# A graph attention layer and an eight-expert feed-forward layer on one core: the one-hots, the counting and the first row gathers of the routing rearranged

## The chip, the cores and the metric

The kernel runs on one core of one Trainium2 chip. The metric is the device time of one execution in microseconds, and each time is given as the median of several runs. The kernel has four parts, one after the other, and all engines meet at the end of each.

## The reference, cut to what matters

There are 6250 nodes of 256 features and 100,000 edges sorted by destination. The graph layer normalises the nodes, projects them, takes a softmax over each node's incoming edges in eight heads, sums the messages, adds the input, applies elu and a second normalisation. Then comes the part in which the change lies:

```python
logits = x @ gate_w + gate_b                 # [6250, 8]
probs = softmax(logits); idx = argmax(probs); prb = probs[idx]
pos = (cumsum(one_hot(idx)) * one_hot(idx)).sum(-1) - 1
kept = pos < C                               # C = 977 rows per expert
buf[idx, pos] = x where kept
hmid = relu(buf @ w1[e] + b1[e])             # 256 -> 1024
ybuf = hmid @ w2[e] + b2[e]                  # 1024 -> 256
out = x + ybuf[idx, min(pos, C - 1)] * prb * kept
```

## The kernel before, in words

**The four parts.** Part one normalises and projects the nodes and writes a schedule of the edges. Part two is the message passing: 74 steps with twelve indirect gathers each, issued by GpSimd at line 599. Part three, the routing part (opened at line 985), finishes the graph layer and works out which token goes to which expert row. Part four (opened at line 1407) runs the experts. Each part is a block with one program per engine. At its end every engine runs a DRAIN, and then all of them meet; the trace puts these instructions on the line that opens the next enclosing scope (153, 495, 985, 1407 for the ends of parts one to four).

**The routing part.** The nodes lie in 49 tiles of 128. First the averages, elu and statistics run pair by pair; meanwhile GpSimd adds a bias to 49 tiles (line 1120) and has nothing else to do after that. Then TensorE turns the tiles and multiplies them with the gate weights; the logits of all tiles stand in one bank of 128 x 392 (49 tiles x 8 experts). From there on:

- VectorE scales the logits and adds the bias (lines 1351 to 1354), takes the maximum and subtracts it; ScalarE takes the exponential (line 1175); VectorE sums, marks the first maximum of each row, and at line 1361 writes the reciprocal of the sum, the probability, into column 256 of `xn1`.
- ScalarE writes the normalised rows into columns 0 to 255 of `xn1` (line 1169), five tiles ahead of the exponential and 44 behind it. SyncE stores `xn1` in seven pieces of 900 KB into the row table `rows_d` in memory (line 1092), each behind its tiles and the first also behind the probability. Seven earlier stores (line 1086) filled the other columns. At the end SyncE waits for all fourteen.
- TensorE counts the marks with a triangular and an all-ones matrix in fp32 (lines 1224, 1225); VectorE scans over the tiles, and from position and expert it works out the slot in lines 1374 to 1383.
- VectorE writes one-hots of the low seven bits and of the upper bits of the slot (lines 1391, 1393), the upper one multiplied by tile number and by partition number (1396, 1398), in two halves of 25 and 24 tiles. TensorE multiplies them tile by tile (line 1231), which gives for each of 64 x 128 slots the token in it; four small operations turn this into the index table `ti` (lines 1401 to 1404).

The one-hots are laid out with the tile number outermost, so the compared values are repeated along the innermost dimension.

**The experts.** Sixteen tiles of up to 512 rows, two per expert. GpSimd gathers four times 128 rows from `rows_d` per tile through `ti` (line 1471) into one of four buffers `xe`, three tiles ahead, and later scatters four times into the output (line 1479). TensorE turns the rows (line 1501), VectorE copies the result (line 1556), TensorE multiplies with w1 (line 1511) and w2 (line 1522). Before its first copy VectorE waits for the biases b1 and b2, which SyncE loads as its first act in this block, since b2's place is in use before:

```python
sp.dma_start(b1s[:, :], b1).then_inc(s_b, 16)                  # line 1449
sp.dma_start(b2s[:, :], b2...to_broadcast([P, NX * D])).then_inc(s_b, 16)
...
sp.wait_ge(s_xe[0], 16 * MT)                                   # the first four gathers
sp.dma_start(out, rows_d[0:N, 0:D]).then_inc(s_oc, 16)         # line 1460
...
dve.memset(zero, 0.0).then_inc(m_z, 1)                         # VectorE, line 1545
dve.wait_ge(m_z, 1)
dve.wait_ge(s_b, 32)
```

The copy at line 1460 writes the first 256 columns of the row table to the output; the scatters come behind it.

Of the kernel before, what the change touches and what calls it, by code (L numbers as in the profile page):

```python
# [89 lines left out]
def build(nc, x, ed, dstp, W, att_s, att_d, bias, ln_s, ln_b, gate_w, gate_b, w1, b1, w2, b2, out):  # L90
# [30 lines left out]
    with ExitStack() as ctx:  # L121
# [857 lines left out]
        ti = etab[:, 0:NT]  # L979
        w1f = sb("w1f", [P, KD, F])  # L980
# [4 lines left out]
        with ExitStack() as c3:  # L985
# [31 lines left out]
            def small(i):  # L1017
# [4 lines left out]
            pos, fp, fe = (xf3[:, i * 512:i * 512 + NE].rearrange("p (t e) -> p t e", e=NX) for i in range(3))  # L1022
            o = 3 * 512
            oh_lo = xf3[:, o:o + NB * P // 2].bitcast(BF16).rearrange("p (t c) -> p t c", c=P)
            o += NB * P // 2
            oh_hi = xf3[:, o:o + NB * NT // 2].bitcast(BF16).rearrange("p (t c) -> p t c", c=NT)
            o += NB * NT // 2
            mvt = xf3[:, o:o + NB * NT].bitcast(BF16).rearrange("p (t i c) -> p t i c", i=2, c=NT)
            o += NB * NT
# [3 lines left out]
            lo_b = sb3("lo_b", [P, NB], BF16)  # L1033
            hi_b = sb3("hi_b", [P, NB], BF16)
            iota_b = sb3("iota_b", [P, P], BF16)
            tcol = sb3("tcol", [P, NB], BF16)
# [3 lines left out]
            mx, ssum, posf, ef, fsum, kept, slot, sfar = (sb3(f"tk{i}", [P, NB]) for i in range(8))  # L1040
# [18 lines left out]
            v_first, p_cum, v_lo, v_hi, p_map, v_prb, s_xst = (  # L1059
                sem3(n) for n in ("v_first", "p_cum", "v_lo", "v_hi", "p_map", "v_prb", "s_xst"))  # L1060
            MH = -(-NB // 2)
# [8 lines left out]
            def _(sp):  # L1070
# [11 lines left out]
                stores = 0  # L1082
                for t0 in range(0, NB, 8):
                    t1 = min(NB, t0 + 8)
                    sp.wait_ge(q_x1, -(-t1 // 2))
                    sp.dma_start(rows_d[t0 * P:t1 * P, 0:D].rearrange("(t p) d -> p t d", p=P), acc_t[:, t0:t1, 0:D]).then_inc(s_xst, 16)
                    stores += 1
                sp.wait_ge(v_prb, 1)
                for t0 in range(0, NB, GT):
# [4 lines left out]
                    stores += 1  # L1094
                sp.wait_ge(s_xst, 16 * stores)

            @block.gpsimd
            def _(pool):
# [7 lines left out]
                pool.iota(iota_b[:, :], [[1, P]], base=0, channel_multiplier=0,  # L1106
                          allow_small_or_imprecise_dtypes=True).then_inc(c_const, 1)
                pool.iota(pcol[:, :], [[0, 1]], base=0, channel_multiplier=1,
                          allow_small_or_imprecise_dtypes=True).then_inc(c_const, 1)
                pool.wait_ge(c_const, 7)  # L1110
# [3 lines left out]

# [507 lines left out]
```

## Time and profile before

| what | us |
|---|---|
| median of 3 runs | 1931.66 (1930.48 to 1931.77) |
| the profiled execution, its own time | 1917.07 |
| its span, first to last instruction | 1915.2 |
| TensorE busy | 1452.0 (76%) |
| VectorE busy | 1247.7 (65%) |
| ScalarE busy | 923.7 (48%) |
| GpSimd busy | 1037.8 (54%) |

The rows below are of the profiled execution. PE is TensorE, PEld its weight loads, DVE VectorE, ACT ScalarE, POOL GpSimd, SP SyncE; a q behind the name is that engine's sequencer. Times count from the first instruction. "idle before" is what an engine waited before an operation, with the work that released it. PEclk is the granted share of TensorE's full clock of 2.4 GHz. A DMA share of 1 means that the 16 DMA engines were busy throughout. The landing time of a DMA counts from its issue to its semaphore.

### The profile page before, as it was taken

What the parts mean: (1) busy time and instruction counts of PE and PEld (TensorE: products, weight loads), DVE (VectorE), ACT (ScalarE), POOL (GpSimd) and SP (SyncE); (2) the same over time, 40 slices, a digit from 0 to 9 for tenths busy, and PEclk for the clock granted to TensorE, in tenths of its full rate; (3) what the DMA queues carried; (4) which work ended last, traced back from release to release, by engine and by line L of the source; (5) the groups of instructions that cost most, each with busy time, mean ns of one, the idle gap of its engine ahead of it and who ended that gap; (6) DMA issues with size and microseconds to landing.
All of it is one profiled execution on the core that took longest, in us unless ns stands there. A gap on an engine that the chain in (4) does not pass through costs nothing. (4 is left out here: it accounts for less than half of the span.)

```text
span 1915.2 us, 41977 instructions
## 1 busy us (share of the span) xinstructions
PE 1452.0 (76%) x10627; PEld 1063.3 (56%) x10627; DVE 1247.7 (65%) x4099; ACT 923.7 (48%) x2743; POOL 1037.8 (54%) x1117
## 2 busy tenths in 40 slices
PE   5737777777777777776776775676937999999997
PEld 4525555555555555555555554442934667666665
DVE  7437777777777777777777775679872445445435
ACT  3655566665666666565666554514651221121121
POOL 1477777777777777777777776234002432332211
PEclk9858788887888878888888887788558999999999
DMA  6444444444444444444444459641476632233300
GB/s 197 121 110 111 111 110 110 110 110 109 109 110 110 109 109 109 110 110 110 110 108 111 108 102 82 60 136 49 111 157 215 176 96 64 80 99 87 100 6 7
DMA packets 163779, 203.30 MB, mean 106 GB/s; under 512 B 80901, under 2 KB 127584, under 8 KB 163500
## 3 DMA queue, kind: packets, MB, share of 16 engines
q0 software_dynamic: 52032, 142.65, 30.8%
q1 hardware_dynamic: 111020, 58.84, 11.8%
q14 instruction: 129, 1.06, 0.2%
q8 instruction: 22, 0.36, 0.1%
q10 hardware_dynamic: 576, 0.39, 0.1%
HBM read 177.07 MB, written 33.90 MB: 110 GB/s over the span
## 5 line engine op out<-in xcount | busy, mean ns | idle before, releaser
L599 POOL DMA_INDIRECT G<-table,ei x888 | 850.8, 958 | 294.0 <-issue 230.4
L736 PE MATMUL bank<-G,oh 128*128 128x264 f32 x1776 | 605.9, 491 | 159.2 <-DVE G L935 155.1
L736 PEld LDWEIGHTS bank<-G,oh 128*128 128x128 f32 x1776 | 399.6, 242 | 257.6 <-issue 171.7
L963 DVE TENSOR_TENSOR acc<-acc,bank 128x264 f32 x444 | 189.1, 426 | 168.2 <-PE bank L736 137.1
L935 DVE TENSOR_TENSOR G<-G,bank 128x1024 f32<-128x1024 f32 x222 | 269.0, 1212 | 0.4 <-ACT bank L620 0.4
L1538 ACT ACTIVATE G<-bank,b1s 128x465 f32<-128x465 f32 (+1 forms) x128 | 85.6, 669 | 380.3 <-PE bank L1511 380.3
L649 ACT ACTIVATE dist<-iota_n,drel 128x128 bf16<-128x128 f32 x740 | 223.6, 387 | 0.0
L1479 POOL DMA_INDIRECT out<-ohT,etab x64 | 67.5, 1055 | 282.8 <-DVE ohT L1591 270.9
L616 ACT COPY scm<-G 128x96 f32<-128x96 f32 x74 | 26.8, 362 | 309.1 <-DMA G<-table,ei 305.1
L1471 POOL DMA_INDIRECT acc<-rows_d,etab x64 | 64.9, 1013 | 182.5 <-POOLq L985 129.6
L633 ACT COPY ohT<-bank 128x768 bf16<-128x768 bf16 x148 | 110.7, 799 | 53.3 <-PE bank L705 52.5
L694 PE MATMUL bank<-ident,scm 128*96 128x128 f32 x74 | 22.8, 308 | 145.7 <-ACT scm L616 95.1
L1556 DVE COPY oh<-bank 128x512 f32<-128x512 f32 x32 | 20.7, 686 | 165.3 <-PE bank L1501 165.2
L685 PE MATMUL bank<-dmb,ohT 128*128 128x16 bf16 x2664 | 78.4, 169 | 54.8 <-DVE dmb L871 49.8
L685 PEld LDWEIGHTS bank<-dmb,ohT 128*128 128x128 bf16 x2664 | 71.7, 96 | 84.8 <-DVE dmb L871 58.3
L1522 PE MATMUL bank<-acc,G 128*128 128x256 f32 (+1 forms) x512 | 112.6, 381 | 1.4 <-ACT G L1538 1.0
L1522 PE MATMUL bank<-w2f,G 128*128 128x256 f32 (+1 forms) x512 | 112.6, 381 | 0.6 <-ACT G L1538 0.3
L1511 PE MATMUL bank<-oh,w1f 128*128 128x512 f32 (+1 forms) x256 | 108.5, 582 | 0.8 <-DVE oh L1556 0.8
L663 ACT CAST oh<-ohT 128x1536 f32<-128x1536 bf16 x74 | 107.7, 1456 | 0.0
L694 PEld LDWEIGHTS bank<-ident,scm 128*96 128x96 f32 x74 | 9.7, 132 | 174.2 <-issue 174.2
L1511 PE MATMUL bank<-oh,acc 128*128 128x512 f32 (+1 forms) x256 | 106.2, 572 | 0.0
L1522 PEld LDWEIGHTS bank<-acc,G 128*128 128x128 f32 (+1 forms) x512 | 94.1, 185 | 18.9 <-issue 2.0
(249 smaller groups left out, 2498.1 us busy)
## 6 DMA issues: line engine op xcount, KB each, us to landing
G<-table,ei POOLq DMA_INDIRECT x888
acc<-in_L_ffn_w SPq DMA_DIRECT2D x8, 1024.0 KB, 7.5
ei<-in_ed SPq DMA_DIRECT2D x420, 4.0 KB
table<-hrow SPq DMA_DIRECT2D x49, 132.0 KB, 1.8
rows_d<-G SPq DMA_DIRECT2D x7, 899.5 KB, 11.0
out<-rows_d SPq DMA_DIRECT2D x1, 6250.0 KB
rows_d<-acc SPq DMA_DIRECT2D x6, 1024.0 KB, 8.0
G<-in_x SPq DMA_DIRECT2D x6, 896.0 KB, 11.0
```

The costliest lines, as they stand in the source:

```text
L599: pool.indirect_dma_start(G[:, r, j * ROW:(j + 1) * ROW], None, table, bass.IndirectOffsetOnAxis(ei[:, r, j, 0:1], 0)).then_inc(s_g[r], 16)
L633: act.copy(ohTb[:, r % 2, half * NH:(half + 1) * NH, :].rearrange("p j e -> p (j e)"), bOHb[half]).then_inc(a_oh, 1)
L649: o = act.activation(dist[:, i, :], iota_n[:, :], ACT.Abs, scale=-1.0, bias=drel[:, r % 2, NJ - NA + i:NJ - NA + i + 1])
L663: act.copy(oh[:, r % 2], ohb[:, r % 2]).then_inc(a_f32, 1)
L685: mm = pe.matmul(bDE[:, j * 16:j * 16 + 16], ohTb[:, r % 2, j, :], dmb[:, r % 2, i, j // SUB, :], start=(i == 0), stop=(i == 2))
L736: mm = pe.matmul(bAG[u % 2][:, 0:ROW], oh[:, r % 2, j, :], G[:, r, j * ROW:(j + 1) * ROW], start=(s == 0), stop=(s == SUB - 1))
L935: dve.tensor_tensor(g[:, :, 0:HC], g[:, :, 0:HC], e.unsqueeze(2).to_broadcast([P, WJ * HEADS, HC]), ALU.mult).then_inc(d_msg, 1)
L963: dve.tensor_tensor(a, a, bAG[u % 2][:, 0:ROW], ALU.add).then_inc(d_acc, 1)
L1479: pool.indirect_dma_start(out, bass.IndirectOffsetOnAxis(ti[0:pm, MT * t + m:MT * t + m + 1], 0), yo[r % 2][0:pm, m, :], None, bounds_chec ...
L1511: mm = pe.matmul(bank[2 + c % 4][:, 0:used[r % 2]], w1s[r // 2][:, k, c * P:(c + 1) * P], xT[r % 2][:, k, 0:used[r % 2]], start=(k == 0), ...
L1522: mm = pe.matmul(bank[6 + m % 2][0:pm, 0:D], h1[r % 2][:, c, m * P:m * P + pm], w2s[r // 2][:, c, :], start=(c == 0), stop=(c == FC - 1))
L1538: act.activation(h1[r % 2][:, c, 0:used[r % 2]], bank[2 + c % 4][:, 0:used[r % 2]], ACT.Relu, bias=b1s[:, bass.ds(e * FC + c, 1)]).then_in ...
```

## The change

**One-hots.** They are laid out with the tile number innermost, 26 and 24 tiles per half, and compared with a pattern `count_c` of 128 x 26 bf16 in which each value stands 26 times. GpSimd writes this pattern once the last averages are through. TensorE reads weights and moving columns with a stride of 26 elements.

**Counting.** Marks, triangle and ones are bf16, and GpSimd makes the bf16 copies.

**Slot.** The expert's offset less a large constant is added to the position of every column, masked, and summed once per row.

**Order.** The bias sum of the logits stands ahead of the wait for the last logits.

**Gathers.** GpSimd waits in the routing part for the index table and all fourteen stores, and issues the four gathers of the first tile there. The first two count on a semaphore of their own; TensorE turns the first half of the first tile behind those two.

```diff
+        CH = SL // 2
+        MT = CH // P
+        EARLY = MT // 2
+        s_xe = [sem(f"s_xe{i}") for i in range(4)]
+        s_xe00 = sem("s_xe00")
...
-            oh_lo = xf3[:, o:o + NB * P // 2].bitcast(BF16).rearrange("p (t c) -> p t c", c=P)
+            oh_lo = xf3[:, o:o + HT * P].bitcast(BF16).rearrange("p (h c t) -> p h c t", h=2, t=HT)
...
-            mvt = xf3[:, o:o + NB * NT].bitcast(BF16).rearrange("p (t i c) -> p t i c", i=2, c=NT)
+            mvt = xf3[:, o:o + 2 * HT * NT].bitcast(BF16).rearrange("p (h i c t) -> p h i c t", h=2, i=2, t=HT)
...
+            count_c = xf3[:, o:o + HT * P // 2].bitcast(BF16).rearrange("p (c t) -> p c t", t=HT)
...
+            first_b = sb3("first_b", [P, NB, NX], BF16)
+            tri_b = sb3("tri_b", [P, P], BF16)
+            ones_b = sb3("ones_b", [P, P], BF16)
...
-                pool.iota(e8[:, :], [[1, NX]], base=0, channel_multiplier=0,
+                pool.memset(ones_b[:, :], 1.0).then_inc(c_const, 1)
+                pool.iota(e8[:, :], [[SL, NX]], base=-FAR, channel_multiplier=0,
                           allow_small_or_imprecise_dtypes=True).then_inc(c_const, 1)
-                pool.iota(tcol[:, :], [[1, NB]], base=1, channel_multiplier=0,
+                pool.iota(tcol[:, :], [[1, 2 * HT]], base=1, channel_multiplier=0,
...
-                pool.iota(iota_b[:, :], [[1, P]], base=0, channel_multiplier=0,
...
+                pool.wait_ge(c_const, 10)
+                pool.tensor_copy(tri_b[:, :], tri[:, :]).then_inc(c_const, 1)
...
+                pool.wait_ge(r_v, NG)
+                pool.iota(count_c, [[1, P], [0, HT]], base=0, channel_multiplier=0,
+                          allow_small_or_imprecise_dtypes=True).then_inc(c_const, 1)
+                pool.wait_ge(v_ti, 1)
+                pool.wait_ge(s_xst, 16 * NSTORE)
+                for m in range(MT):
+                    pool.indirect_dma_start(xe[0][:, m, :], None, rows_d, bass.IndirectOffsetOnAxis(ti[:, m:m + 1], 0),
+                                            bounds_check=NB * P - 1, oob_is_err=False).then_inc(s_xe00 if m < EARLY else s_xe[0], 16)
...
                 pe.wait_ge(v_first, 1)
-                pe.matmul(bank[4][:, 0:NE], tri[:, :], first.rearrange("p t e -> p (t e)"), start=True, stop=True)
-                pe.matmul(bank[5][:, 0:NE], ones[:, :], first.rearrange("p t e -> p (t e)"), start=True,
+                pe.matmul(bank[4][:, 0:NE], tri_b[:, :], first_b[:, :, :].rearrange("p t e -> p (t e)"), start=True, stop=True)
+                pe.matmul(bank[5][:, 0:NE], ones_b[:, :], first_b[:, :, :].rearrange("p t e -> p (t e)"), start=True,
                           stop=True).then_inc(p_cum, 1)
-                for h in range(2):
-                    pe.wait_ge(v_lo, h + 1)
+                for h, (t0, t1, _) in enumerate(halves):
                     pe.wait_ge(v_hi, h + 1)
-                    for t in range(h * MH, min(NB, (h + 1) * MH)):
-                        mm = pe.matmul(bank[6][:, 0:2 * NT], oh_lo[:, t, :], mvt[:, t].rearrange("p i c -> p (i c)"),
+                    for t in range(t0, t1):
+                        mm = pe.matmul(bank[6][:, 0:2 * NT], oh_lo[:, h, :, t - t0], mvt[:, h, :, :, t - t0].rearrange("p i c -> p (i c)"),
                                        start=(t == 0), stop=(t == NB - 1))
                 mm.then_inc(p_map, 1)
...
-                dve.wait_ge(s_par, 32)
-                dve.wait_ge(w_l, NG)
...
-                chained(dve.tensor_tensor(L, bank[4][:, 0:NE].rearrange("p (t e) -> p t e", e=NX), over_e(rs), ALU.mult), False)
+                dve.wait_ge(s_par, 32)
                 chained(dve.tensor_tensor(tot, over_e(nmr), over_t(cs), ALU.mult))
+                chained(dve.tensor_tensor(tot, tot, over_t(gb), ALU.add))
+                dve.wait_ge(w_l, NG)
+                chained(dve.tensor_tensor(L, bank[4][:, 0:NE].rearrange("p (t e) -> p t e", e=NX), over_e(rs), ALU.mult))
                 chained(dve.tensor_tensor(L, L, tot, ALU.add))
-                chained(dve.tensor_tensor(L, L, over_t(gb), ALU.add))
...
-                chained(dve.tensor_tensor(first, eq, used, ALU.is_gt))
-                dve.wait_ge(c_const, 9)
-                dve.tensor_scalar(first[:, NB - 1, :], first[:, NB - 1, :], vcol[:, 0:1], None, ALU.mult).then_inc(v_first, 1)
+                dve.wait_ge(c_const, 13)
+                chained(dve.tensor_tensor(first_b[:, :, :], eq, used, ALU.is_gt))
+                dve.tensor_scalar(first_b[:, NB - 1, :], first_b[:, NB - 1, :], vcol[:, 0:1], None, ALU.mult).then_inc(v_first, 1)
...
-                chained(dve.tensor_tensor(fp, pos, first, ALU.mult), False)
-                chained(dve.tensor_tensor(fe, first, e8[:, :].unsqueeze(1).to_broadcast([P, NB, NX]), ALU.mult))
-                chained(dve.tensor_reduce(posf[:, :], fp, AX_X, ALU.add), False)
-                chained(dve.tensor_reduce(ef[:, :], fe, AX_X, ALU.add), False)
-                chained(dve.tensor_reduce(fsum[:, :], first, AX_X, ALU.add))
-                chained(dve.scalar_tensor_tensor(kept[:, :], posf[:, :], float(CAP), fsum[:, :], ALU.is_lt, ALU.mult), False)
-                chained(dve.scalar_tensor_tensor(slot[:, :], ef[:, :], float(SL), posf[:, :], ALU.mult, ALU.add))
-
-                chained(dve.scalar_tensor_tensor(sfar[:, :], slot[:, :], -float(FAR), kept[:, :], ALU.add, ALU.mult))
+                dve.wait_ge(v_first, 1)
+                chained(dve.scalar_tensor_tensor(kept, pos, float(CAP), first_b[:, :, :], ALU.is_lt, ALU.mult), False)
+                chained(dve.tensor_tensor(spot, pos, e8[:, :].unsqueeze(1).to_broadcast([P, NB, NX]), ALU.add))
+                chained(dve.tensor_tensor(spot, spot, kept, ALU.mult))
+                chained(dve.tensor_reduce(sfar[:, :], spot, AX_X, ALU.add))
                 chained(dve.tensor_scalar(sidx[:, :], sfar[:, :], float(FAR), None, ALU.add))
...
-                for h in range(2):
-                    t0, t1 = h * MH, min(NB, (h + 1) * MH)
-                    k = t1 - t0
-                    chained(dve.tensor_tensor(oh_hi[:, t0:t1, :], iota_b[:, 0:NT].unsqueeze(1).to_broadcast([P, k, NT]),
-                                              hi_b[:, t0:t1].unsqueeze(2).to_broadcast([P, k, NT]), ALU.is_equal), False)
-                    dve.tensor_tensor(oh_lo[:, t0:t1, :], iota_b[:, :].unsqueeze(1).to_broadcast([P, k, P]),
-                                      lo_b[:, t0:t1].unsqueeze(2).to_broadcast([P, k, P]), ALU.is_equal).then_inc(v_lo, 1)
-                    dve.wait_ge(v_, link[0])
-                    chained(dve.tensor_tensor(mvt[:, t0:t1, 0, :], oh_hi[:, t0:t1, :],
-                                              tcol[:, t0:t1].unsqueeze(2).to_broadcast([P, k, NT]), ALU.mult), False)
-                    chained(dve.tensor_scalar(mvt[:, t0:t1, 1, :], oh_hi[:, t0:t1, :], pcol[:, 0:1], None, ALU.mult))
+                chained(dve.tensor_copy(lo_b[:, 0:NB], lo_i[:, :]), False)
+                chained(dve.tensor_copy(hi_b[:, 0:NB], hi_i[:, :]))
+                for h, (t0, t1, k) in enumerate(halves):
+                    chained(dve.tensor_tensor(oh_hi[:, h, :, 0:k], count_c[:, 0:NT, 0:k],
+                                              hi_b[:, t0:t0 + k].unsqueeze(1).to_broadcast([P, NT, k]), ALU.is_equal), False)
+                    chained(dve.tensor_tensor(oh_lo[:, h, :, 0:k], count_c[:, :, 0:k],
+                                              lo_b[:, t0:t0 + k].unsqueeze(1).to_broadcast([P, P, k]), ALU.is_equal))
+                    chained(dve.tensor_tensor(mvt[:, h, 0, :, 0:k], oh_hi[:, h, :, 0:k],
+                                              tcol[:, t0:t0 + k].unsqueeze(1).to_broadcast([P, NT, k]), ALU.mult), False)
+                    chained(dve.tensor_scalar(mvt[:, h, 1, :, 0:k], oh_hi[:, h, :, 0:k], pcol[:, 0:1], None, ALU.mult))
...
+                dve.engine_nop().then_inc(v_ti, 1)
...
-                sp.wait_ge(s_xe[0], 16 * MT)
+                sp.wait_ge(s_xe[0], 16 * (MT - EARLY))
                 sp.dma_start(out, rows_d[0:N, 0:D]).then_inc(s_oc, 16)
...
-                    if s < NI:
+                    if 0 < s < NI:
...
-                    pe.wait_ge(s_xe[r], 16 * MT * (n + 1))
                     for half in range(2):
+                        if half == 0 and isinstance(t, int) and t == 0:
+                            pe.wait_ge(s_xe00, 16 * EARLY)
+                        elif half == 0 or (isinstance(t, int) and t == 0):
+                            arrived(pe, t, r, n)
...
-                    dve.wait_ge(s_xe[r], 16 * MT * (n + 1))
```

## Rows read from the trace of the kernel before

**Rows 1.** Chain that ended last: shares by engine, then pieces (start us, us, what).

```profile
PE 23%; DVE 1%; issue 0%; ACT 0%; DMA 0%; POOL 0%; ACTq 0%; DVEq 0%; POOLq 0%
...
1446.20 3.40 DMA acc<-rows_d,etab
1452.40 16.22 PE bank L1511 x32
```

**Rows 2.** End of the routing block, line 985: ns min/median/max, first and last start.

```profile
L985 POOLq DRAIN  x1: 8207/8207/8207, 1304.5 to 1304.5; - x1
...
L985 SPq COMPARE_BRANCH  x1: 38/38/38, 1441.1 to 1441.1; - x1
L985 SPq DRAIN  x1: 7/7/7, 1441.2 to 1441.2; - x1
```

**Rows 3.** SyncE's waits, 1420 to 1445: us in total, times, longest.

```profile
SPq L985 <- DMA rows_d<-G: 15.8, 1, 15.8
```

**Rows 4.** Stores of the row table, line 1092: issues, then landing.

```profile
L1092 SPq DMA_DIRECT2D rows_d<-G x7: 359/359/360, 1405.0 to 1424.8; - x7
...
DMA to landing us min/median/max: 6.3/11.0/16.2
```

**Rows 5.** Stretches: length, busy by engine, PEclk, DMA share, GB/s.

```profile
1430.00:1435.00 5.00, 1.63 (x16) 1.66 (x17) 3.17 (x3) 0.00 (x0) 0.00 (x0) 0.80 1.05 180
...
1438.00:1440.00 2.00, 0.00 (x0) 0.00 (x0) 0.00 (x0) 0.00 (x0) 0.00 (x0) 0.96 0.00 0
```

**Rows 6.** VectorE and TensorE in the routing, in time: start us, us, operation [idle before].

```profile
1410.71 0.57 DVE L1368 COPY ohT<-bank 128x392 f32<-128x392 f32 x1 [3.07 <-PE bank L1225]
...
1419.73 3.48 DVE L1393 TENSOR_TENSOR x_sb<-iota_b,lo_b 128x3200 bf16<-128x3200 bf16 x1
...
1433.37 2.72 PE L1231 MATMUL bank<-x_sb 128*128 128x128 bf16 x24 [4.44 <-DVEq L1399]
1436.78 0.22 DVE L1404 TENSOR_TENSOR etab<-idf,bank 128x64 int32<-128x64 f32 x1
```

**Rows 7.** ScalarE, the exponential of the routing.

```profile
1402.67 0.53 ACT L1175 ACTIVATE oh<-oh 128x392 f32<-128x392 f32 x1 [0.68 <-DVE oh L1356]
```

**Rows 8.** GpSimd iotas at the block's start, and VectorE beside its additions.

```profile
1272.16 0.17 POOL L1104 IOTA tcol<- 128x49 bf16 x1
1272.29 0.24 POOL L1106 IOTA iota_b<- 128x128 bf16 x1
...
1305.26 7.41 DVE L1248 TENSOR_TENSOR mean<-st 128x24 f32<-128x24 f32 x1
```

**Rows 9.** GpSimd, first and fourth row gather.

```profile
1442.23 1.05 POOL L1471 DMA_INDIRECT acc<-rows_d,etab  x1 [129.62 <-POOLq L985]
...
1446.20 0.99 POOL L1471 DMA_INDIRECT acc<-rows_d,etab  x1 [0.30 <-issue]
```

**Rows 10.** DRAINs behind GpSimd's DMAs: message passing (three rows), end of the kernel.

```profile
1214.60 0.95 POOL L599 DMA_INDIRECT G<-table,ei  x1 [0.30 <-issue]
...
1232.61 0.36 ACT L616 COPY scm<-G 128x96 f32<-128x96 f32 x1 [8.01 <-DMA G<-table,ei]
...
L495 POOLq DRAIN  x1: 25353/25353/25353, 1209.2 to 1209.2; - x1
...
L1407 POOLq DRAIN  x1: 3322/3322/3322, 1911.7 to 1911.7; - x1
```

**Rows 11.** The bias load (issue; KB and us to landing) and VectorE's first two copies.

```profile
1441.86 0.42 SPq L1450 DMA_DIRECT2D x_sb<-in_L_ffn_b  x1
...
x_sb<-in_L_ffn_b SPq DMA_DIRECT2D x1, 1024.0 KB, 4.9
...
1450.90 1.45 DVE L1556 COPY oh<-bank 128x512 f32<-128x512 f32 x2 [8.23 <-PE bank L1501]
```

**Rows 12.** Stretch in which TensorE's clock rises (columns as in group 5).

```profile
1449.00:1452.00 3.00, 1.97 (x8) 1.57 (x8) 1.04 (x2) 0.00 (x0) 2.39 (x3) 0.50 0.77 157
...
1456.00:1457.00 1.00, 1.00 (x3) 0.48 (x2) 0.00 (x0) 0.69 (x1) 0.69 (x2) 0.55 0.86 183
```

More of the change, by code:

```diff
@@ L979, in build @@
         ti = etab[:, 0:NT]
+        CH = SL // 2
+        MT = CH // P
+        FETCH = 3
+        EARLY = MT // 2
+        oe = KD * F + FC * D
+        xe = [acc[:, oe + i * MT * XR:oe + (i + 1) * MT * XR].rearrange("p (m d) -> p m d", m=MT) for i in range(4)]
+        assert oe + 4 * MT * XR <= NB * ROW
+        s_xe = [sem(f"s_xe{i}") for i in range(4)]
+        s_xe00 = sem("s_xe00")
         w1f = sb("w1f", [P, KD, F])
@@ L1032, in build @@
             hi_i = sb3("hi_i", [P, NB], I32)
[L1033 to L1036, printed above, removed]
+            lo_b = sb3("lo_b", [P, 2 * HT], BF16)
+            hi_b = sb3("hi_b", [P, 2 * HT], BF16)
+            tcol = sb3("tcol", [P, 2 * HT], BF16)
+            first_b = sb3("first_b", [P, NB, NX], BF16)
+            tri_b = sb3("tri_b", [P, P], BF16)
+            ones_b = sb3("ones_b", [P, P], BF16)
             pcol = sb3("pcol", [P, 1])
@@ L1039, in build @@
             idf = sb3("idf", [P, NT])
-            mx, ssum, posf, ef, fsum, kept, slot, sfar = (sb3(f"tk{i}", [P, NB]) for i in range(8))
+            mx, ssum, sfar = (sb3(f"tk{i}", [P, NB]) for i in range(3))
             acc_t = acc[:, :].rearrange("p (t g) -> p t g", g=ROW)
@@ L1058, in build @@
             s_xr = [sem3(f"s_xr{i}") for i in range(-(-NB // GT))]
-            v_first, p_cum, v_lo, v_hi, p_map, v_prb, s_xst = (
-                sem3(n) for n in ("v_first", "p_cum", "v_lo", "v_hi", "p_map", "v_prb", "s_xst"))
-            MH = -(-NB // 2)
+            v_first, p_cum, v_ti, v_hi, p_map, v_prb, s_xst = (
+                sem3(n) for n in ("v_first", "p_cum", "v_ti", "v_hi", "p_map", "v_prb", "s_xst"))
+            NSTORE = -(-NB // 8) + -(-NB // GT)
             v_nmr, v_dl = sem3("v_nmr"), sem3("v_dl")
@@ L1081, in _ @@
                 sp.dma_start(w2f[:, :, :], w2[0].rearrange("(c p) d -> p c d", p=P)).then_inc(s_wt[0], 16)
-                stores = 0
                 for t0 in range(0, NB, 8):
@@ L1093, in _ @@
                                  xn1[:, t0:t1, :]).then_inc(s_xst, 16)
-                    stores += 1
-                sp.wait_ge(s_xst, 16 * stores)
+                sp.wait_ge(s_xst, 16 * NSTORE)
             @block.gpsimd
@@ L1191, in _ @@
                 pe.wait_ge(s_par, 32)
-                pe.wait_ge(c_const, 9)
+                pe.wait_ge(c_const, 12)
                 for k in range(KD):
@@ L1416, in build @@
             assert 0 < last_m <= P
-            FETCH = 3
             def rows(r, m):
@@ L1425, in build @@
             w2s = [w2f[:, :, :], acc[:, o:o + FC * D].rearrange("p (c d) -> p c d", c=FC)]
-            o += FC * D
-            xe = [acc[:, o + i * MT * XR:o + (i + 1) * MT * XR].rearrange("p (m d) -> p m d", m=MT) for i in range(4)]
-            assert o + 4 * MT * XR <= NB * ROW and MT * NI == NT
+            assert MT * NI == NT
             h1 = [G[:, 2 * i:2 * i + 2, :].rearrange("p a b -> p (a b)")[:, 0:FC * CH].rearrange("p (c n) -> p c n", c=FC)
@@ L1440, in build @@
             s_oc = sem4("s_oc")
-            s_xe = [sem4(f"s_xe{i}") for i in range(4)]
             s_out = [sem4(f"s_out{i}") for i in range(4)]
@@ L1445, in build, with arrived @@
             block = c4.enter_context(nc.Block())
+            def arrived(eng, t, r, n):
+                if isinstance(t, int) and t == 0:
+                    eng.wait_ge(s_xe00, 16 * EARLY)
+                eng.wait_ge(s_xe[r], 16 * (MT * (n + 1) - (EARLY if r == 0 else 0)))
             @block.sync
```

26 lines of the change are left out of this document (14 added, 12 removed).

## The prediction

> **What bounds the kernel now.** I read the chain of waits first. TensorE is 23% of it, and it is all of the chain's time from 1452.40 us, the first expert matmul, to the tail; before that stand the evacuating copies, the transposes and the landing of the fourth row gather [rows 1]. So the change is worth what it moves that first matmul; behind it the expert part only shifts.
>
> What holds the gathers? They are in the next block, and all engines meet at a block's end. The rows of line 985 show when each came there: GpSimd had been through since 1312.7, SyncE came at 1441.1 [rows 2]. SyncE's own waits say why: 15.8 us for the stores of the row table [rows 3]. The seven stores are issued from 1405.0 to 1424.8 and the last lands 16.2 us after its issue, at 1441.0 [rows 4]. Late in that stretch the DMA engines are still full (share 1.05), and after 1438 nothing is left to move [rows 5]: a saturated stream, whose end moves only with its start. VectorE has the token map at 1437.0 [rows 6], 4.0 us before the stores land. The routing arithmetic has slack; the stores have none.
>
> **The arithmetic.** Of the six VectorE operations between the last logits and the exponential, 0.57 us each by a copy of the same 392 elements [rows 6], two move in front of the wait for the logits. The exponential waits 0.68 us for VectorE today [rows 7]; all of that goes, and 0.7 us is also the most that can go, its function table being loaded then. The reciprocal, which is what releases the first store, and the ScalarE normalisations follow, so the store stream starts 0.7 us earlier and lands at 1440.3. This is the only part of the arithmetic that reaches the path.
>
> The counting matmuls keep VectorE waiting 3.07 us [rows 6]; in bf16 they save between nothing and nearly all of it, I take half, 1.5. Eight steps from position to slot become four, about 0.9 us less. The one-hots, 12,800 elements per partition at today's 1.1 ns [rows 6], are 14 us; the new layout may save nothing or much of it. So without any gain from the one-hots the map is ready at 1437.0 - 0.7 - 1.5 - 0.9 = 1433.9. The map matmuls now read weights and moving columns with a stride, which no row shows. The last 24 take 2.72 us today [rows 6]; they could take more than three times that before they passed 1440.3. That landing is the cover for all of these savings and for the stride; without it they would count in full. On the path I cost them at nothing.
>
> **The counting pattern on GpSimd.** It is 128 x 26 bf16 elements, written after the last averages. By the iotas of 49 and 128 elements, 0.17 and 0.24 us [rows 8], it lasts an estimated 3.1 us. The danger is VectorE: a statistics operation on 24 elements took 7.41 us while GpSimd added rows, and ended within 0.1 us of GpSimd's last addition [rows 2, 8]. The next such operation falls into the iota, and TensorE behind it takes its pace from VectorE at that point. So the cost is at most 3.1 us; a gain is excluded, since nothing is removed there. The row is of a GpSimd operation that reads its operands; the iota only writes, so I take 0. The Trainium skill (SBUF — State Buffer, "SBUF: two separate sides") says that a Vector operation with two SBUF inputs contends only with a GpSimd operation that reads SBUF; by its rule the sum is the one below, by the held row up to 3.1 us more.
>
> **The gathers.** GpSimd waits for map and stores, then issues four gathers inside the routing block. Today the first starts at 1442.23, which is 1.2 us after the stores have landed; in the change it follows the wait directly, by 0.3 us (the gap between two gathers [rows 9]) to 1.2. I take 0.8: 1441.1. That is only 1.1 us earlier than now, since the same stores gate it. The fourth starts 3.97 us later, ends on GpSimd at 1446.1 and lands 3.4 us after its start, at 1448.5 [rows 1, 9].
>
> What is queued behind them? The block's end. GpSimd is now the last to reach it, through a DRAIN, and two rows price a DRAIN behind GpSimd's own DMAs. After the message passing the last gather ended on GpSimd at 1215.55, ScalarE had its data at 1232.6, and the DRAIN ended at 1234.6: 19 us after the engine, 2.0 after the data. At the kernel's end it lasted 3.32 us although the code waits for all scatters before it [rows 10]. With additions pending it ended with them [rows 2]. So it waits for the transfers and some 2 to 3.3 us more. I take 2.0, from the row that is also a gather into SBUF: 1450.5. The ends are 1446.1, if it waits for the engine alone, and 1451.8.
>
> Then the cover that goes. SyncE issues the expert biases first in the next block, the large one 0.7 us after its own drain, and that takes 4.9 us to land [rows 2, 11]. VectorE waits for both before its first copy. Today they are there at 1446.8, 4.1 us ahead of that copy at 1450.90, hidden by the gathers. In the change the gathers have landed before the block begins, and the load stands alone: issued at 1451.2, landed at 1456.1. TensorE's eight transposes fit in between. The two copies take 1.45 us [rows 11], and the first expert matmul starts at 1457.6.
>
> **The sum.** Stores 1440.3, first gather 1441.1, fourth landed 1448.5, DRAIN 1450.5, biases 1456.1, copies 1457.6; against 1452.40 that is +5.2 us. TensorE's clock: from 1449 on it is granted 0.50 (1.2 GHz), and it rises at the end of the stretch 1456 to 1457 [rows 12], so about 4.5 us of expert matmuls run at half pace. If the transposes raise it before the first matmul, up to 2.3 us come back; if it rises 7.3 us after the first matmul, as it does now after the first transpose, 1.4 us are lost; I take 0. SyncE's copy of the table to the output goes out some 2 us later than now, behind the bias load, and the gathers of the second tile from about 1451.5; TensorE needs those after 16.2 us of matmuls [rows 1], so nothing is added. The profiled execution, 1917.07 us for a span of 1915.2, becomes 1922.3. The median of the runs shown is 14.6 us longer and is shifted alike: 1931.66 + 5.2 = 1936.9, about 1937. Its own range, with gather start, drain, clock and a bias load that shares the DMA engines with the table copy, is 1933.5 to 1940.
>
> **The rivals.** Not slower: the DRAIN covers only GpSimd's own work. For it speaks that SyncE's DRAIN takes 7 ns [rows 2]; against it both rows behind DMAs. It would end at 1446.1, the biases would land at 1451.7 and the first matmul start at 1453.2: +0.8 us, 1932.5, no change that can be told. It decides at the block's end: with a DRAIN that ends before 1449.2 the loss stays under 0.2%, which is about what a measurement of this kernel can tell from no change (3.9 us). The Trainium skill (VectorE: DVE Perf Modes, "The DRAIN you can't avoid") calls the DRAINs around a program a constant of about 12 ns on all engines; by that rule this rival is the outcome, and GpSimd's 25.35 us and 3.32 us disagree.
>
> A second: the DRAIN waits, but the biases land before the transposes are done. Those then end at about 1453, a copy and the matmul follow at 1454: +1.6 us, 1933.3. For it speaks only that the DMA engines are empty at that moment.
>
> A third: nothing that is added costs anything. The first half's transposes run while the third and fourth gather land, of the 2.8 us between landing and first matmul [rows 1] some 1.8 follow the landing at 1448.5, and the first matmul starts at 1450.3: -2.1 us, 1929.6. Even this is within 0.2%: the gathers are "issued in the routing part", but only 1.1 us earlier, and in that sense the change doesn't do what it says.
>
> A fourth: the iota holds VectorE as well; then up to +8.3 us, 1940.0.
>
> **The numbers.** The forecast has 0.60, the first rival 0.18, the second, third and fourth 0.06 each; 0.04 is for a gain whose place I don't see. A part of the forecast, 0.04, lies under 3.9 us. So faster 0.04, same 0.18 + 0.06 + 0.06 + 0.04 = 0.34, slower 0.62. The range goes from the first rival with 1 us for its gather start and clock, 1931.5, to the upper end of the fourth with the same, 1940.8.
>
> **What the changed profile would show.** The last store landing near 1440.3, with VectorE's map ready well before; the first gather near 1441; at the block's end GpSimd last, with a DRAIN that ends after 1450; SyncE's bias loads behind it; VectorE's first copy released by the bias load and not by TensorE; the first expert matmul near 1457.6 and an unchanged length from there to the end. I am wrong if GpSimd's DRAIN ends with its fourth gather, or if the copies wait for TensorE.

## The result, and the profile after

The changed kernel takes 1939.63 us, the median of 6 runs (1936.50 to 1943.76), against 1930.81 us for the kernel before on the same chip (6 runs, 1926.12 to 1931.77). The ratio is 1.0049, with a 95% interval of 1.0039 to 1.0059: some 9.5 us slower by that ratio, with 8.8 us between the medians. The profiled execution took 1943.76 us for a span of 1942.1; it is the slowest of the six, 4.1 us above their median.

The chain that ended last, by engine, and its pieces around the first expert matmul (start us, us, what):

```profile
PE 22%; DVE 1%; issue 0%; ACT 0%; DMA 0%; POOL 0%; ACTq 0%; DVEq 0%; SPq 0%; POOLq 0%
...
1471.54 0.34 SPq L1464
1471.88 0.05 issue
1471.93 4.74 DMA x_sb<-in_L_ffn_b
...
1476.76 1.30 DVE oh L1574 x2
...
1478.10 17.02 PE bank L1529 x32
```

Where the landing of a gather stood [rows 1], there is now SyncE's issue of the biases and their landing. The first matmul starts at 1478.10. Line 994 is now the end of the routing block, line 1107 the stores and line 1144 the early gathers (ns min/median/max, first and last start us; then us from issue to landing):

```profile
L994 SPq COMPARE_BRANCH  x1: 38/38/38, 1462.3 to 1462.3; - x1
L994 SPq DRAIN  x1: 7/7/7, 1462.5 to 1462.5; - x1
L994 POOLq DRAIN  x1: 6787/6787/6787, 1464.5 to 1464.5; - x1
```

```profile
L1107 SPq DMA_DIRECT2D rows_d<-G x7: 359/359/360, 1422.1 to 1441.9; - x7
...
DMA to landing us min/median/max: 6.7/13.3/20.3
```

```profile
L1144 POOL DMA_INDIRECT acc<-rows_d,etab x4: 1006/1006/1092, 1463.2 to 1467.2; - x4
...
DMA to landing us min/median/max: 3.5/3.8/3.9
```

The stores have landed at 1462.3, where SyncE's wait for them ends. The first gather starts 0.9 us behind them, the fourth at 1467.2; it lands 3.9 us later, the longest of the four, at 1471.1. GpSimd's DRAIN ends at 1464.5 + 6.8 = 1471.3. In the kernel before, the first matmul stood 1452.40 - 1441.0 = 11.4 us behind the landing [rows 1, 4]; now it is 1478.1 - 1462.3 = 15.8 us.

ScalarE and VectorE, in time (start us, us, operation [idle before]): the exponential; the counting's result, the one-hots of the first half, the map, the first copies in the expert part.

```profile
1419.75 0.53 ACT L1200 ACTIVATE oh<-oh 128x392 f32<-128x392 f32 x1
```

```profile
1425.65 0.57 DVE L1391 COPY ohT<-bank 128x392 f32<-128x392 f32 x1 [0.93 <-PE bank L1250]
...
1432.92 1.89 DVE L1410 TENSOR_TENSOR x_sb<-x_sb,lo_b 128x3328 bf16<-128x3328 bf16 x1
...
1447.88 0.23 DVE L1417 TENSOR_SCALAR empt<-bank 128x64 f32<-128x64 f32 x1 [7.26 <-PE bank L1255]
...
1448.54 0.22 DVE L1420 TENSOR_TENSOR etab<-idf,bank 128x64 int32<-128x64 f32 x1
...
1476.76 1.29 DVE L1574 COPY oh<-bank 128x512 f32<-128x512 f32 x2 [4.01 <-DMA x_sb<-in_L_ffn_b]
```

The map is ready at 1448.8, which is 29.0 us behind the start of the exponential; before it was 34.3 us [rows 6, 7]. It then waits 13.5 us for the stores.

Behind the stores' landing the first matmul has thus lost 4.4 us, which is less than half of the loss. Most of what is left appears in a part in which not a line was changed, the message passing (line 599; ns min/median/max, first and last start us):

```profile
L599 POOL DMA_INDIRECT G<-table,ei x888: 952/957/1272, 88.7 to 1231.7; - x178
```

From the first of its 888 gathers to the last it is 1143.0 us. The kernel before was run and profiled again as the first experiment below; there the median gather takes 949 ns and the stretch 1133.4 us.

### The profile page after: what moved, and what is told of

Same layout as the page of the kernel before. It is cut to its first block and busy times, and to the rows that moved or that the text cites. A ratio compares the mean times of both kernels' runs of the same rounds, so it can differ in the third digit from the quotient of the medians.

```text
span 1942.1 us, 41981 instructions
## 1 busy us (share of the span) xinstructions
PE 1457.5 (75%) x10625; PEld 1065.8 (55%) x10625; DVE 1242.0 (64%) x4095; ACT 924.7 (48%) x2743; POOL 1052.2 (54%) x1121
## 5 line engine op out<-in xcount | busy, mean ns | idle before, releaser
L599 POOL DMA_INDIRECT G<-table,ei x888 | 859.4, 968 | 300.3 <-issue 232.2
L1540 PEld LDWEIGHTS bank<-w2f,G 128*128 128x128 f32 (+1 forms) x512 | 94.1, 185 | 17.5 <-issue 2.0
```

Of the source, the lines that this page charges most:

```text
L599: pool.indirect_dma_start(G[:, r, j * ROW:(j + 1) * ROW], None, table, bass.IndirectOffsetOnAxis(ei[:, r, j, 0:1], 0)).then_inc(s_g[r], 16)
L1540: mm = pe.matmul(bank[6 + m % 2][0:pm, 0:D], h1[r % 2][:, c, m * P:m * P + pm], w2s[r // 2][:, c, :], start=(c == 0), stop=(c == FC - 1))
```

## The experiments

Twelve kernels were run, each beside runs of the kernel before on its chip. First: where do the 9.5 us lie, in the early gathers, in the arithmetic, or in a longer store stream (40.2 us from first issue to landing, against 36.0 [rows 4])?

**The kernel before again**, without an edit.

> The kernel before once more, for its trace alone: how far do the seven stores of the row table (36.0 us from the first issue to the last landing in the trace of before, 40.1 in the trace of the changed kernel) vary between executions? If the stores' length is set by the program, 36 us again, within 1 us. If it varies from execution to execution, anything between 35 and 41.

It took 1929.52 us (the median of 20 runs beside it is 1926.96). Its stores were issued from 1413.6 to 1433.5 and the last landed 19.8 us later: 39.7 us from first issue to landing. So the stream can be this long without any change, and the 40.2 of the changed kernel says nothing of the change. In the twelve traces of these experiments the length goes with the chip: 38.6 to 39.7 us in the four from the chip of this run, 35.0 to 36.7 us in the eight from three other chips, and old and new arithmetic stand in both groups. The message passing of this execution:

```profile
L599 POOL DMA_INDIRECT G<-table,ei x888: 949/949/1267, 89.6 to 1223.0; - x178
```

**The arithmetic alone**: the changed kernel, with the first four gathers back in the expert part.

```diff
-                pool.wait_ge(v_ti, 1)
-                pool.wait_ge(s_xst, 16 * NSTORE)
-                for m in range(MT):
-                    pool.indirect_dma_start(xe[0][:, m, :], ...)
...
-                    if 0 < s < NI:
+                    if s < NI:
                         fetch(s, s % 4, s // 4)
```

> The change without its early gathers: one-hots, counting, slot and order as in the change, the four gathers back in the expert part. If the whole loss comes from the gathers' move (DRAIN and bias load), this is 0.7 us faster than before, ratio 0.9996, and the stores take 36 us. If the new arithmetic slows the stores (strided reads by TensorE, or VectorE's packed operations), they take 40 us here too and the ratio is about 1.0018 (+3.4 us).

1934.16 us, ratio 1.0036 (1.0022 to 1.0050). Neither expectation held; the stores took 38.6 us. Its first expert matmul stands 11.7 us behind the landing, as in the kernel before run again, so the routing gives no reason; the gathers of the message passing do:

```profile
L599 POOL DMA_INDIRECT G<-table,ei x888: 956/960/1270, 88.1 to 1226.9; - x178
```

**The early gathers alone**, with the old arithmetic: the edit is the rest of the change's diff.

> The kernel before with the early gathers alone. If the gathers' move makes the loss, the first expert matmul comes 15.9 us after the stores' landing as in the changed kernel (11.4 before), with some 0.8 us of clock: +5.3 us, ratio 1.0027; if it makes all of it, up to 1.0049. If the stores are slowed by the arithmetic, the stores take 36 us here.

1932.45 us, ratio 1.0028 (1.0019 to 1.0038), or 5.4 us, as expected. From its end of the block (line 994) and its chain:

```profile
L994 SPq COMPARE_BRANCH  x1: 38/38/38, 1450.2 to 1450.2; - x1
...
L994 POOLq DRAIN  x1: 6517/6517/6517, 1452.4 to 1452.4; - x1
```

```profile
1459.58 6.02 DMA x_sb<-in_L_ffn_b
...
1467.02 16.43 PE bank L1528 x32
```

The bias load lies bare on the chain, and the matmul starts 16.8 us behind the landing (1467.0 less 1450.2, where SyncE's wait for the stores ends). The message passing is as before: 949 ns. The stores took 39.4 us here, with the old arithmetic, so it is not the arithmetic that makes them long.

**The bias wait moved to its first use**, in the changed kernel.

```diff
-                sp.dma_start(b2s[:, :], b2...to_broadcast([P, NX * D])).then_inc(s_b, 16)
+                sp.dma_start(b2s[:, :], b2...to_broadcast([P, NX * D])).then_inc(s_b2, 16)
...
-                act.wait_ge(s_b, 32)
+                act.wait_ge(s_b, 16)
...
-                dve.wait_ge(s_b, 32)
...
                 def finish(t, r, n):
                     e = 2 * n + r // 2
+                    if isinstance(t, int) and t == 0:
+                        dve.wait_ge(s_b2, 16)
```

> The changed kernel, but VectorE waits for the large bias load only at its first use, behind the first matmuls, and ScalarE only for the small one. If the uncovered bias load is a term, the first expert matmul follows the eight transposes, about 2.9 us after the engines meet instead of 6.6: 3.7 us less than the changed kernel, ratio to before about 1.003. If the copies were held by something else, no gain: 1.0049.

1932.34 us, ratio 1.0026 (1.0017 to 1.0035). The load is off the chain, which now goes from the block's end through the transposes and one copy:

```profile
1467.98 1.96 PE bank L1520 x8
...
1469.95 0.70 DVE oh L1574
...
1470.70 16.73 PE bank L1530 x32
```

The matmul stands 11.8 us behind the landing, so what the early gathers lost is back: waiting for the bare bias load was the whole of it, and the DRAIN alone costs nothing on the path. But the kernel is still slower than the one before, and its gathers in the message passing have a median of 957 ns.

So a second cause was left, and it came with the new arithmetic. In the source of these kernels not a line of the message passing or of what runs ahead of it differs: the same gathers take longer in another program. What is different is what comes later, on GpSimd or on TensorE and VectorE.

**GpSimd's additions alone**, in the kernel before.

```diff
+                pool.memset(ones_b[:, :], 1.0).then_inc(c_const, 1)
...
+                pool.memset(lo_b[:, NB:2 * HT], 0.0).then_inc(c_const, 1)
+                pool.memset(hi_b[:, NB:2 * HT], 0.0).then_inc(c_const, 1)
...
+                pool.tensor_copy(tri_b[:, :], tri[:, :]).then_inc(c_const, 1)
...
+                pool.iota(count_c, [[1, P], [0, HT]], base=0, channel_multiplier=0,
+                          allow_small_or_imprecise_dtypes=True).then_inc(c_const, 1)
```

> The kernel before with what the change adds to GpSimd's part of the routing block (three memsets, the copy of the triangle to bf16, the 128x3328 bf16 iota), none of it used, and iota_b kept. Nothing ahead of the routing block differs by a byte, and GpSimd's program is 1003 instructions long, as in the kernel after, where the kernel before has 998. Theory G (what was added on GpSimd slows each of the 888 gathers of the message passing): the gathers' median rises from 946 to 949 ns to 957 to 960 ns, the message passing ends 7 to 9 us later, and the ratio is about 1.004. Theory X (it comes from the changed programs of TensorE or VectorE, or of their lengths): the gathers stay at 946 to 949 ns and the ratio is 1.000, within 0.001. The routing itself gains and loses nothing here in either, since the iota lies under work of VectorE and under the stores.

1930.16 us, ratio 1.0041 (1.0027 to 1.0055): GpSimd, though nothing uses what it adds.

```profile
L599 POOL DMA_INDIRECT G<-table,ei x888: 953/960/1267, 86.7 to 1226.7; - x178
```

**The arithmetic, with GpSimd's part as before**: VectorE makes the tables instead.

```diff
...
+                dve.memset(ones_b[:, :], 1.0)
+                dve.tensor_copy(tri_b[:, :], tri[:, :])
+                chained(dve.tensor_copy(count_c, iota_b[:, :].unsqueeze(2).to_broadcast([P, P, HT])))
```

> The new arithmetic without the early gathers, and with GpSimd's part of the routing block as it was before the change: VectorE makes the ones, the bf16 triangle and the count table, behind the reciprocal of the probabilities, where the stores cover it. Theory G: the gathers of the message passing are back at 946 to 949 ns, and the ratio falls from the 1.0036 of the arithmetic alone to 0.999 to 1.001. Theory X: they stay at 957 to 960 ns and the ratio at 1.003 to 1.004.

1922.49 us, ratio 1.0003 (0.9992 to 1.0013).

```profile
L599 POOL DMA_INDIRECT G<-table,ei x888: 946/946/1271, 84.9 to 1216.3; - x178
```

**The arithmetic without the copy**: the one operation of a kind that GpSimd's program did not have before.

```diff
-                pool.tensor_copy(tri_b[:, :], tri[:, :]).then_inc(c_const, 1)
+                pool.affine_select(out=tri_b[:, :], in_=ones_b[:, :], compare_op=ALU.is_ge, fill=0.0, base=0,
+                                   pattern=[[1, P]], channel_multiplier=-1).then_inc(c_const, 1)
```

> The new arithmetic without the early gathers, with the bf16 triangle made by a select from the bf16 ones, so that GpSimd does no copy between types (an operation that the kernel before has nowhere on GpSimd), while its program keeps its 1002 instructions. If within theory G it is that kind of operation that counts: gathers at 946 to 949 ns, ratio 0.999 to 1.001. If it is the number of GpSimd's instructions, the iota, or theory X: 957 to 960 ns and 1.003 to 1.004.

1922.88 us, ratio 0.9998 (0.9987 to 1.0009). The memsets, the long iota and the number of GpSimd's instructions are all still there; without the copy the gathers are back.

```profile
L599 POOL DMA_INDIRECT G<-table,ei x888: 946/948/1272, 86.5 to 1219.7; - x178
```

**One small copy**, in the kernel before, into a tile that nothing reads, first to bf16 (e8 in the second expectation) and then in fp32 alone:

```diff
+                pool.wait_ge(c_const, 8)
+                pool.tensor_copy(unused[:, :], tri[:, 0:1]).then_inc(c_const, 1)
```

> The kernel before with one instruction more: GpSimd copies one 128x1 column of the triangle from fp32 to bf16 into an unused tile, in the routing block, some 40 us after the last gather of the message passing is issued. Theory K (a GpSimd operation of a kind that the program has nowhere else makes each of its row gathers slower to issue, also those that run before it): the gathers' median is 952 to 960 ns, the message passing ends 7 to 9 us later, ratio about 1.004, though the copy itself takes some 0.1 us. Theory S (it is the work of the copy, 128x128, or the whole of the additions): 946 to 949 ns and a ratio of 1.000, within 0.001.

> The same with an fp32 tile, so that the copy changes no type. If within theory K any copy on GpSimd counts: as e8, 952 to 960 ns and about 1.004. If only one that changes the type does: 946 to 949 ns and 1.000.

To bf16: 1930.86 us, ratio 1.0044 (1.0030 to 1.0058). In fp32: 1931.89 us, ratio 1.0043 (1.0030 to 1.0056). One instruction of 0.19 us costs some 8 us. GpSimd's groups of the first (busy us, mean ns, idle before), then its gathers and those of the second:

```profile
L599 POOL DMA_INDIRECT G<-table,ei x888 | 859.7, 968 | 296.8 <-issue 228.2 <-PE bank L736 52.7 <-POOLq L153 15.8
...
L1117 POOL CAST unused<-tri 128x1 bf16<-128x1 f32 x1 | 0.2, 188 | 0.1
```

```profile
L599 POOL DMA_INDIRECT G<-table,ei x888: 953/960/1272, 88.7 to 1228.4; - x178
```

```profile
L599 POOL DMA_INDIRECT G<-table,ei x888: 953/960/1272, 90.0 to 1231.1; - x178
```

The same group in the kernel before, run again, has a mean of 958 ns:

```profile
L599 POOL DMA_INDIRECT G<-table,ei x888 | 851.0, 958 | 301.5 <-issue 232.5 <-PE bank L736 50.9 <-POOLq L153 18.1
```

Ten nanoseconds more on each of 888 gathers are 8.9 us. It is neither the amount of work nor the change of type. In time (start us, us), most gathers of the kernel with the copy take 0.96 us and now and then one takes 1.16. Such long ones stand in the kernel before as well, so it is the common gather that has grown; the first row is of the kernel before run again, the others are of the kernel with the copy to bf16:

```profile
505.18 0.95 POOL L599 DMA_INDIRECT G<-table,ei  x1 [0.30 <-issue]
...
506.49 1.16 POOL L599 DMA_INDIRECT G<-table,ei  x1 [0.30 <-issue]
507.94 0.96 POOL L599 DMA_INDIRECT G<-table,ei  x1 [0.30 <-PE bank L736]
509.21 0.96 POOL L599 DMA_INDIRECT G<-table,ei  x1 [0.30 <-issue]
```

The gathers of the expert part, which run behind the copy, have grown as much, from a mean of 1015 ns in the kernel before run again to 1025 with the copy to bf16; over all traces their median is 998 to 1002 ns without a copy and 1006 to 1010 with one:

```profile
L1471 POOL DMA_INDIRECT acc<-rows_d,etab x64 | 65.0, 1015 | 186.7 <-POOLq L985 133.5
...
L1474 POOL DMA_INDIRECT acc<-rows_d,etab x64 | 65.6, 1025 | 183.2 <-POOLq L985 128.9
```

**The changed kernel without the copy**, by the same select as above, and **the same with the bias wait moved**.

> The kernel after, with the bf16 triangle made by a select on GpSimd and no copy there. If the slower gathers came from the copy alone and add to the rest: gathers at 946 to 949 ns, the first expert matmul 15.8 to 16.8 us behind the stores' landing, and 1.0049 less the 0.0036 to 0.0041 that the copy cost in the arithmetic-only kernels, so a ratio of 1.001 to 1.003. If the early gathers were what made the kernel slow together with it: still above 1.004.

> The kernel after without the copy, and with VectorE waiting for the second bias load only where its first output needs it. If the two causes are all there is: gathers at 946 to 949 ns, the first expert matmul 11.5 to 12 us behind the landing, and a ratio of 0.999 to 1.0005 (the exponentials 0.7 us earlier, the clock some 0.9 us against it). If a third cause is left: above 1.001.

The first: 1928.60 us, ratio 1.0031 (1.0018 to 1.0044), just over the upper end of what was expected; its matmul stands 16.1 us behind the landing. The second: 1924.42 us, ratio 1.0002 (0.9992 to 1.0012). With both causes taken out nothing of the loss is left. Their chains:

```profile
1456.46 5.13 DMA x_sb<-in_L_ffn_b
...
1463.02 16.96 PE bank L1530 x32
```

```profile
1455.05 1.96 PE bank L1521 x8
...
1457.03 0.70 DVE oh L1575
...
1457.78 15.51 PE bank L1531 x32
```

**One kind of operation fewer on GpSimd**: can gathers be made faster than before in the same way?

```diff
-                pool.affine_select(out=ident[:, :], in_=ident[:, :], compare_op=ALU.not_equal, fill=1.0, base=0,
...
+                dve.tensor_scalar(ident[:, :], iota_n[:, :], pidx[:, 0:1], None, ALU.is_equal).then_inc(s_const, 1)
...
+                dve.tensor_scalar(tri[:, :], iota_n[:, :], pidx[:, 0:1], None, ALU.is_ge).then_inc(v_tri, 1)
```

> The kernel before with one kind of GpSimd operation fewer: its four selects (for the identity, the last row's mark, the triangle and the tail's mark) are comparisons of an iota with a partition number on VectorE, some 0.2 us each at the start of the program and of the routing block. If every kind of operation that GpSimd's program holds costs its row gathers something, as the copy did: gathers below 946 ns, by up to the copy's 10 ns, the message passing up to 9 us shorter, and a ratio down to 0.995, which would beat both kernels. If the copy is a case of its own: gathers at 946 to 949 ns and a ratio of 1.000, within 0.001.

1921.03 us, ratio 0.9991 (0.9980 to 1.0001), with gathers as before (the edit moves line 599 to 598). The selects cost nothing that can be told, and no version was found that beats the kernel before for certain.

```profile
L598 POOL DMA_INDIRECT G<-table,ei x888: 942/946/1269, 88.5 to 1220.5; - x178
```

All kernels side by side. "Stretch" is from the start of the first gather of line 599 to that of the last, "behind" the start of the first expert matmul behind the landing of the stores:

| kernel | copy on GpSimd | median gather, ns | stretch, us | behind, us | ratio |
|---|---|---|---|---|---|
| before (profile shown first) | no | 946 | 1129.4 | 11.4 | |
| before again | no | 949 | 1133.4 | 11.7 | |
| early gathers alone | no | 949 | 1134.4 | 16.8 | 1.0028 |
| arithmetic, GpSimd as before | no | 946 | 1131.4 | 11.6 | 1.0003 |
| arithmetic, no copy | no | 948 | 1133.2 | 11.5 | 0.9998 |
| changed, no copy | no | 946 | 1130.3 | 16.1 | 1.0031 |
| changed, no copy, bias wait late | no | 949 | 1133.4 | 12.0 | 1.0002 |
| no select | no | 946 | 1132.0 | 11.6 | 0.9991 |
| changed | yes | 957 | 1143.0 | 15.8 | 1.0049 |
| arithmetic alone | yes | 960 | 1138.8 | 11.7 | 1.0036 |
| changed, bias wait late | yes | 957 | 1138.5 | 11.8 | 1.0026 |
| GpSimd's additions alone | yes | 960 | 1140.0 | 11.9 | 1.0041 |
| one small copy, to bf16 | yes | 960 | 1139.7 | 11.6 | 1.0044 |
| one small copy, fp32 | yes | 960 | 1141.1 | 11.8 | 1.0043 |

The two groups do not overlap: the mean stretch is 1132.2 us without the copy and 1140.2 us with it, 8.0 us apart. Three of the chips ran kernels of both groups, and on each of them the groups stay apart, by 4.8, 7.7 and 8.6 us. The gathers' own busy time parts them more evenly: 850.6 to 853.1 us without the copy, 858.9 to 861.7 us with it. The first matmul comes 4 to 5 us later wherever the gathers are early and VectorE waits for both bias loads, and nowhere else.

## Why the prediction was right, and where it was not

It forecast 1937.0 us, 5.3 us over the median before; the measured median is 1939.63, inside the range. The place and the mechanism that it named are there, and the early gathers alone cost 5.4 us. But the whole loss is 9.5 us, and the rest comes from a cause that no step of it names. That the total still lies inside the range is in part luck: the upper end was opened for the iota, which cost nothing, and the copy used it. (The fourth rival's 1940.0 us with 1 us more is 1941.0 and not 1940.8.)

- **Stores and exponential: right.** The exponential starts 1419.75 - 1351.52 = 68.2 us behind the last elu of VectorE (its row stands below), against 1402.67 - 1333.78 = 68.9 before: the 0.7 us. All traces agree, 68.2 with the new arithmetic and 68.9 with the old. The last elu before:

```profile
1333.78 0.40 DVE L1280 SCALAR_TENSOR_TENSOR acc<-oh,bank 128x256 f32<-128x256 f32 x1
```

The first store follows the exponential by 2.3 us in both, and the landing stays the gate. That the arithmetic lies under it is shown by the two kernels with new arithmetic and no copy, 1.0003 and 0.9998: 5.3 us less up to the map are worth nothing measurable.

- **One-hots, counting, slot: right at nothing.** The long one-hot takes 1.89 us for 3328 elements, 0.57 ns each against 1.09 [rows 6]. The Trainium skill (VectorE: DVE Perf Modes, "Mode 2×_1P — pack two bf16 into one 32-bit read") says that an operation on two tensors can do two elements at once where all are 16 bits wide with a step of one; these rows agree, the old layout having repeated its compared value along the innermost dimension. Part of the gain goes back in the map matmuls: the last 35 take 8.11 us on TensorE, 0.23 us each, against 0.11 [rows 6], and VectorE waits 7.26 us for them. It is the stride and not the clock: while the last 24 or 25 of these matmuls ran, the granted clock was 0.50 (1.2 GHz) in every trace, and there 24 take 2.72 us in each kernel with the old layout and 25 take 5.61 or 5.62 us in each with the new one. The first row is of the kernel before run again, the others are of the changed kernel (the last as in [rows 5], with the clock third from the end):

```profile
1442.01 2.72 PE L1231 MATMUL bank<-x_sb 128*128 128x128 bf16 x24 [4.44 <-DVEq L1399]
...
1439.74 8.11 PE L1255 MATMUL bank<-x_sb 128*128 128x128 bf16 x35
...
1442.00:1447.00 5.00, 5.00 (x24) 3.17 (x23) 0.00 (x0) 0.00 (x0) 0.00 (x0) 0.50 1.06 179
```

- **The pattern on GpSimd: right at nothing.** The iota takes 5.25 us and not the estimated 3.1, but the operation of VectorE that falls into it takes 0.20 us:

```profile
1352.00 5.25 POOL L1139 IOTA x_sb<- 128x3328 bf16 x1 [21.99 <-DVE acc L1304]
```

```profile
1351.52 0.41 DVE L1304 SCALAR_TENSOR_TENSOR acc<-oh,bank 128x256 f32<-128x256 f32 x1
...
1352.95 0.20 DVE L1272 TENSOR_TENSOR mean<-st 128x25 f32<-128x25 f32 x1
```

The rule of the Trainium skill that the prediction weighed there (SBUF — State Buffer, "SBUF: two separate sides") held.

- **First gather: right**, 0.9 us behind the landing where 0.8 was taken. The fourth landed 8.8 us behind the stores, where the steps gave 8.2.
- **The DRAIN: right in kind, its tail mis-sized.** It waits for the gathers' data, but ends 0.2 us behind it and not 2.0, in all five traces with early gathers; 2.0 was the tail behind the much longer message passing [rows 10], and why it is longer there was not settled. The constant of some 12 ns that the Trainium skill gives (VectorE: DVE Perf Modes, "The DRAIN you can't avoid") is for the DRAINs at a program's ends; this one, at the end of a block, lasted 6.79 us. The first rival, a DRAIN that covers only GpSimd's own work, is out.
- **The bias load: right.** Issued 0.6 us behind the DRAIN (0.7 taken), it lands in 4.74 us (4.9), VectorE waits 4.01 us for it, and the copies take 1.30 us (1.45). With the steps' sum the matmul would stand 17.3 us behind the landing; it stands 15.8, and the difference is mostly the DRAIN's tail. Against 11.4 before, and with the exponential's 0.7 us, the routing part costs about 3.7 us in these two traces where 5.2 were forecast.
- **Clock at nothing: not contradicted.** The first 32 expert matmuls take 17.02 us against 16.22 [rows 1]; over the runs here they take 15.6 to 17.0 us with the old arithmetic and 15.5 to 17.0 with the new.
- **Missing: the copy.** The prediction costed what GpSimd's additions do beside other work, but not what they do to the rest of GpSimd's program. The copy's 0.3 us were in no term. Its price by the totals is 1.0049 less 1.0031, some 3.5 us, in the changed kernel, and 1.0041 to 1.0044, some 8 us, in the kernel before; each of these ratios is uncertain by 0.0010 to 0.0014, and by the traces it is 8.0 us. The two prices do not add up: 5.4 us for the early gathers and some 8 us for the copy are more than the 9.5 us that the changed kernel loses. Part of that can be the uncertainty of the ratios; the rest was not found. With the 1.0031 of the kernel without the copy, the median would be 1936.8 us, next to the forecast.

Why a copy that runs behind the last of these gathers makes them slower was not settled. What is shown is that one GpSimd copy in the routing block does it, in each of the three sizes and types tried, and that the select, the long iota, the memsets and the number of GpSimd's instructions don't. The Trainium skill (GPSIMD Engine Reference, "2.1 Instruction dispatch") describes each GpSimd operation as a software routine that is found through a table, at some tens of cycles for each instruction; by that alone the 888 gathers would cost the same in every program, and here they don't: 958 to 961 ns on average without the copy, 967 to 970 with it. Whether it matters where the routines lie, or what the copy leaves behind for the next execution, the profiles don't say. A copy ahead of the gathers was not tried.

## What to carry to other kernels

After any edit to GpSimd's program, compare the nanoseconds of the DMAs that it issues, also in the parts that the edit doesn't touch: where 888 gathers set the pace, one small copy cost 8 us, and the same table made by a select cost nothing. A DMA moved ahead of a block's end keeps that end waiting for its data, and takes the cover from whatever the next block loads first; put such a wait where the data is used, and the move is neutral. Where a saturated stream of stores ends a part, faster arithmetic under it is worth only what it brings the first store forward.

## What the runs showed of the hardware that was not expected

- One GpSimd copy of 128x1, 0.19 us, raises the median of the program's indirect gathers from 946 to 949 ns to 957 to 960 ns, those included that run before it, and the later ones alike.
- A GpSimd DRAIN behind four gathers into SBUF ends 0.2 us after their data, in five traces.
- A stream of seven stores, 6.3 MB, lands 38.6 to 39.7 us behind its first issue in four traces from one chip and 35.0 to 36.7 us in eight from three other chips.
- A matmul of 128 bf16 columns, with its weight load, takes 0.22 us on TensorE when weights and columns are read with a stride of 26 elements and 0.11 us with unit stride, both at a granted clock of 0.50.
- A GpSimd iota of 3328 bf16 elements per partition takes 5.25 us, 1.6 ns an element, and did not hold the operation of VectorE that fell into it.
